# Sums of the read products moved from VectorE to TensorE in the last two bodies of a recurrent kernel

**Trace summary.** One profiled execution on the slowest core, in us unless ns is written; L12 is line 12 of the kernel. 1 busy time (PEld: TensorE's weight loads), 2 busy tenths in 40 slices (PEclk: granted clock), 3 DMA queues, 4 the chain that ended last, 5 costly groups with the idle time before them and its releaser, 6 DMA issues.

```text
span 496.9 us, 6161 instructions
## 1 busy us (share of the span) xinstructions
PE 379.5 (76%) x1343; PEld 224.6 (45%) x1343; DVE 450.4 (91%) x1700; ACT 272.2 (55%) x560; POOL 359.9 (72%) x288
## 2 busy tenths in 40 slices
PE   5879778778779897777878986898876576585626
PEld 2245335344634356453455545453644253164515
DVE  5889999999994997859999999999999999999984
ACT  4475993884798168834774369534643334033322
POOL 3643539929779947997698959996789759833962
PEclk9988999979996897999957997798759555575665
DMA  5233835231942194086405760474228110301233
GB/s 127 33 73 86 169 69 132 61 52 48 192 92 40 52 208 86 21 169 149 75 0 139 148 125 4 116 151 95 32 48 176 43 22 21 85 1 22 65 84 84
DMA packets 158250, 42.20 MB, mean 85 GB/s; under 512 B 141379, under 2 KB 156163, under 8 KB 158214
## 3 DMA queue, kind: packets, MB, share of 16 engines
q1 hardware_dynamic: 156390, 41.36, 39.2%
q10 hardware_dynamic: 1824, 0.46, 0.5%
HBM read 22.40 MB, written 19.14 MB: 84 GB/s over the span
## 4 chain that ended last, share of the span: by engine, by line
DVE 38%; PE 28%; POOL 12%; ACT 12%; issue 6%; DMA 3%; ACTq 1%; SPq 0%; POOLq 0%; DVEq 0%
PE PJ L1947 7%; DVE R L1489 6%; POOL PQ L644 5%; DVE S L1658 4%; DVE MP L1633 4%; DVE D_B L1640 4%; DVE D_B L1648 4%; DVE VP L1577 3%; PE PJ L1959 3%; DVE D_B L1584 3%; PE GATE_B L1985 2%; PE PJ L1950 2%; DVE S L1669 2%; POOL ZR L722 2%; PE UP_B L2029 2%
## 5 line engine op out<-in xcount | busy, mean ns | idle before, releaser
L1947 PE MATMUL PJ<-XC,w_tap 128*128 128x512 f32 x184 | 91.9, 645 | 5.3 <-ACT XC L952 3.3
L644 POOL TENSOR_TENSOR PQ<-S,Q 128x2048 f32<-128x2048 f32 (+4 forms) x25 | 73.7, 2976 | 4.1 <-DVE S L1669 4.1
L1947 PEld LDWEIGHTS PJ<-XC,w_tap 128*128 128x128 f32 x184 | 37.6, 209 | 50.2 <-issue 45.4
L1658 DVE SCALAR_TENSOR_TENSOR S<-S,GA,D_B 128x64 f32<-128x64 f32 x256 | 59.5, 274 | 0.3
L1577 DVE TENSOR_TENSOR VP<-LB,D_B 128x48 f32<-128x48 f32 x256 | 58.1, 227 | 0.4 <-DMA LB<-z_scratch 0.4
L1633 DVE TENSOR_TENSOR MP<-S,K_B 128x256 f32<-128x256 f32 x128 | 53.6, 419 | 3.7
L1648 DVE TENSOR_TENSOR D_B<-K_B,DT 128x256 f32<-128x256 f32 x128 | 54.1, 423 | 1.2
L1640 DVE TENSOR_REDUCE D_B<-MP 128x32 f32<-128x256 f32 x128 | 53.5, 418 | 0.3
L1584 DVE TENSOR_REDUCE D_B<-VP 128x16 f32<-128x48 f32 x256 | 51.7, 202 | 0.1
L2029 PE MATMUL UP_B<-w_gu,XQT 128*128 128x352 f32 x64 | 30.1, 557 | 27.2 <-DVE HID L1448 24.3
L1489 DVE TENSOR_REDUCE R<-PQ 128x256 f32<-128x2048 f32 (+5 forms) x18 | 38.8, 2158 | 8.5 <-POOL PQ L644 7.2
(11 more groups left out here) (263 smaller groups left out, 991.5 us busy)
## 6 DMA issues: line engine op xcount, KB each, us to landing
z_scratch<-ZR SPq DMA_DIRECT2D x8, 768.0 KB, 4.6
LB<-z_scratch SPq DMA_DIRECT2D x8, 768.0 KB, 6.2
OC<-reads_scratch SPq DMA_DIRECT2D x16, 256.0 KB, 3.3
qk_scratch<-ZQ SPq DMA_DIRECT2D x7, 512.0 KB, 4.3
LB<-qk_scratch SPq DMA_DIRECT2D x7, 512.0 KB, 4.4
v_scratch<-ZV SPq DMA_DIRECT2D x8, 256.0 KB, 3.3
LB<-v_scratch SPq DMA_DIRECT2D x8, 256.0 KB, 3.4
reads_scratch<-VH SPq DMA_DIRECT2D x8, 256.0 KB, 3.1
```

Source lines behind the costliest of these rows:

```text
L644: g.tensor_tensor(PQ[x][:, m0:m1, :, 0:HD].rearrange("q m (h j) i -> q (m h) j i", j=HD), S[:, slot:slot + n].rearrange("q m h j i -> q (m ...
L1658: ins = v.scalar_tensor_tensor(S[:, new, hl].rearrange("q j i -> q (j i)"), S[:, slot, hl].rearrange("q j i -> q (j i)"), GA[p][:, hl, m:m ...
L1947: ins = mm(o, w_tap[:, (TAP_OF if c else TAP_OF0)[u], j, :], XC[:, :, j:j + CT], start=(j == 0), stop=(j == TAPS - 1))
```

**Timings so far.**

| | before |
|---|---|
| time, median of 3 runs | 497.17 us (496.21 to 497.72) |
| profiled execution: time / span | 498.96 us / 496.9 us |
| VectorE (DVE) busy | 450.4 us (91%) |
| TensorE (PE) busy | 379.5 us (76%) |
| GpSimd (POOL) busy | 359.9 us (72%) |
| ScalarE (ACT) busy | 272.2 us (55%) |
| chain that ended last, by engine | DVE 38%, PE 28%, POOL 12%, ACT 12% |
| on that chain, `R<-PQ` reductions (L1489) | 6% |
| on that chain, `PQ<-S,Q` multiplies (L644) | 5% |

**Reference program.**

```python
def step(carry, x):
    vec, St = carry
    u, r, c, ca, sa, qt, kt, vt, at, bt = x
    vp = jnp.einsum('bpi,pij->bpj', vec.reshape(b, D // 2, 2), W_block)
    ...
    vec_new = u * rot + r * c
    pred = jnp.einsum('bhij,bhi->bhj', St, kt)
    delta = vt - pred
    S_new = at[..., None, None] * St + bt[..., None, None] * (kt[..., :, None] * delta[..., None, :])
    read = jnp.einsum('bhij,bhi->bhj', S_new, qt)
    return ((vec_new, S_new), (vec_new, read))
...
m = _rmsnorm(reads, rms_m_w).reshape(b, s, D)
vread = _rmsnorm(vec_states, rms_v_w)
s = (jnp.concatenate([m, vread], axis=-1) @ W_out + b_out) * jax.nn.sigmoid(og_in)
...
h = jax.nn.silu(fp4_linear(xn, w_gate)) * fp4_linear(xn, w_up)
g = jax.nn.silu(fp4_linear(h, w_down))
x = x + s * g
```

**Patch.** In bodies 6 and 7 the sums over the read products of chunks 5 and 6 are made by TensorE: products with the identity are added up in PSUM, 8 for the odd steps and 9 for the even, and ScalarE squares the sums out of PSUM and copies them to `R` (`reads_copy`). The last chunk's reads are made in three pieces, pairs 0 to 7, 8 to 12 and 13 to 15. The first two are multiplied by Pool and summed by TensorE. Of the third, VectorE multiplies the odd steps and Pool the even ones, and VectorE sums both. `mean_squares_last` squares only the last piece and then sums all squares at once. The gates of the last chunk alternate between two PSUM banks for the up products (`up_bank`); its first `h_mul` moves into body 6, and the others, `h_scale` and `reads_inv`, come earlier in the last body. In the last body ScalarE makes `h_offset` ahead of the reads' squares, and Pool makes the last chunk's `gates` before the second piece. The last chunk's vector product on TensorE starts ahead of some waits.

```diff
@@ -10,6 +10,8 @@
 EARLY = 13
+MID = 8
+PE_READS = 5
...
@@ -222,6 +224,13 @@
             return PJ[0] if c == NC - 2 else O_B
+
+        def up_bank(c, t):
+            return PJ[1] if c == NC - 1 and t % 2 == 0 else UP_B
+
+        def reads_bank(bank, m0=0, m1=NM):
+
+            return bank[:, :].rearrange("q (x m l) -> q x m l", x=2, l=LO)[:, :, m0:m1, :]
...
@@ -668,30 +677,29 @@
-            def early_odd(ch):
+            def early_reads(ch, m0, m1):
                 c, p = num(ch), ch[1]
-                pool.wait_ge(s["state"], NM * c + EARLY)
+                pool.wait_ge(s["state"], NM * c + m1)
                 pool.wait_ge(s["q_odd"], c + 1)
-                pool.wait_ge(s["rd_red"], 2 * c - 1)
-                reads_times(ch, 1, 0, EARLY, NM * p + 1, s["reads_early"])
-
-            def early_even(ch):
+                pool.wait_ge(s["rd_red"], 2 * c)
+                reads_times(ch, 1, m0, m1, NM * p + 1 + m0, s["reads_early"])
+                reads_times(ch, 0, m0, m1, NM * p + m0, s["reads_early"])
+                own_delta(ch, m0, m1, s["reads_early"], 1)
+
+            def late_even(ch):
+
                 c, p = num(ch), ch[1]
-                pool.wait_ge(s["rd_red"], 2 * c)
-                reads_times(ch, 0, 0, EARLY, NM * p, s["reads_early"])
-                own_delta(ch, 0, EARLY, s["reads_early"], 1)
-
-            def late_reads(ch):
-                c, p = num(ch), ch[1]
-                pool.wait_ge(s["state"], NM * c + NM)
-                reads_times(ch, 1, EARLY, NM, NM * p + 1 + EARLY)
+                pool.wait_ge(s["state"], NM * c + NM - 1)
                 reads_times(ch, 0, EARLY, NM, NM * p + EARLY)
-                own_delta(ch, EARLY, NM, s["reads"], 2)
+                pool.wait_ge(s["delta"], NM * c + NM)
+                own_delta(ch, EARLY, NM, s["reads"], 3)
             def reads_norm(ch):
                 (k, p), c = ch, num(ch)
                 pool.wait_ge(s["rms_inv"], c + 1)
+                if c >= PE_READS:
+                    pool.wait_ge(s["r_copy"], c - PE_READS + 1)
...
@@ -850,14 +858,14 @@
                     reads_norm(prv)
+                    early_reads(ch, 0, MID)
                     finish(prv2)
-                    early_odd(ch)
-                    early_even(ch)
+                    gates(ch)
+                    early_reads(ch, MID, EARLY)
             def after():
                 last = (NC // 2 - 1, 1)
-                late_reads(last)
-                gates(last)
+                late_even(last)
                 finish((NC // 2 - 1, 0))
...
@@ -1122,6 +1130,22 @@
+            def reads_copy(ch, part=None):
+
+                c = num(ch)
+                m0, m1 = ((0, MID), (MID, EARLY))[part] if c == NC - 1 else (0, NM)
+                src = reads_bank(PJ[0] if c < NC - 1 else (GATE_B, UP_B)[part], m0, m1)
+                if c == NC - 1:
+                    act.wait_ge(s["early_red"], 2 * part + 2)
+                else:
+                    act.wait_ge(s["rd_red"], 2 * c + 2)
+                act.wait_ge(s["rms_sum"], c)
+                a.activation(RS[:, :].rearrange("q (x m l) -> q x m l", x=2, l=LO)[:, :, m0:m1, :].rearrange("q x m l -> q x (m l)"),
+                             src.rearrange("q x m l -> q x (m l)"), ACT.Square, scale=HD ** -0.5).then_inc(s["rsq"], 1)
+                act.wait_ge(s["reads"], 6 * c)
+                a.activation(R[:, :, m0:m1, :].rearrange("q x m l -> q x (m l)"), src.rearrange("q x m l -> q x (m l)"), ACT.Copy)\
+                    .then_inc(s["r_copy"], 1)
+
...
@@ -1130,7 +1154,7 @@
             def last_sqrt():
-                act.wait_ge(s["last_sum"], 4)
+                act.wait_ge(s["last_sum"], 2)
...
@@ -1328,7 +1352,10 @@
                         vec_square(prv2)
-                    reads_square(prv)
+                    if c > PE_READS:
+                        reads_copy(prv)
+                    else:
+                        reads_square(prv)
...
@@ -1362,21 +1389,23 @@
                     silu_down(prv)
+                    h_offset(ch)
                     vec_sqrt(prv2)
-                    reads_square(prv)
-                    h_offset(ch)
+                    reads_copy(prv)
                     vec_scale(prv2)
                     reads_sqrt(prv)
-                    vec_square(prv)
                     for t in range(NG):
                         copy_ht(ch, t)
+                    vec_square(prv)
                     silu_down(ch)
                     vec_sqrt(prv)
+                    reads_copy(ch, 0)
+                    vec_scale(prv)
+                    reads_copy(ch, 1)
             def after():
-                last, last2 = (NC // 2 - 1, 1), (NC // 2 - 1, 0)
+                last = (NC // 2 - 1, 1)
                 last_sqrt()
-                vec_scale(last2)
...
@@ -1445,7 +1474,7 @@
                     dve.wait_ge(s["ht_tr"], NG * (c - 1))
-                v.tensor_tensor(HID[ch[1]][:, t * F:(t + 1) * F], SG[t % 2][:, :], UP_B[:, 0:F], MUL).then_inc(s["hmul"], 1)
+                v.tensor_tensor(HID[ch[1]][:, t * F:(t + 1) * F], SG[t % 2][:, :], up_bank(c, t)[:, 0:F], MUL).then_inc(s["hmul"], 1)
...
@@ -1477,18 +1506,35 @@
-            def reads_reduce(ch, x, m0=0, m1=NM):
-
-                c = num(ch)
-                if m1 < NM:
-                    dve.wait_ge(s["reads_early"], 1 if x else 3)
-                else:
-                    dve.wait_ge(s["reads"], 6 * c + (1 if x else 4))
+            def reads_reduce(ch, x):
+
+                c = num(ch)
+                dve.wait_ge(s["reads"], 6 * c + (1 if x else 4))
                 if past(6 * c):
                     dve.wait_ge(s["reads"], 6 * c)
-                ins = v.tensor_reduce(R[:, x, m0:m1, :].rearrange("q m l -> q (m l)"),
-                                      PQ[x][:, m0:m1, :, :].rearrange("q m l i -> q (m l) i"), AX.X, ADD)
-                ins.then_inc(s["rd_red" if m1 == NM else "early_red"], 1)
+                v.tensor_reduce(R[:, x, :, :].rearrange("q m l -> q (m l)"),
+                                PQ[x][:, :, :, :].rearrange("q m l i -> q (m l) i"), AX.X, ADD).then_inc(s["rd_red"], 1)
+
+            def late_odd(ch):
+
+                c, p = num(ch), ch[1]
+                dve.wait_ge(s["state"], NM * c + NM)
+                dve.wait_ge(s["q_odd"], c + 1)
+                dve.wait_ge(s["rd_red"], 2 * c)
+                v.tensor_tensor(PQ[1][:, EARLY:NM, :, 0:HD].rearrange("q m (h j) i -> q (m h) j i", j=HD),
+                                S[:, NM * p + 1 + EARLY:NM * p + 1 + NM].rearrange("q m h j i -> q (m h) j i"),
+                                bcast(Q[p][:, 1, EARLY:NM, :].rearrange("q m (h i) -> q (m h) i", i=HD), 2, HD), MUL)\
+                    .then_inc(s["late_odd"], 1)
+
+            def late_reduce(ch, x):
+
+                c = num(ch)
+                if x:
+                    dve.wait_ge(s["late_odd"], 1)
+                else:
+                    dve.wait_ge(s["reads"], 6 * c + 4)
+                v.tensor_reduce(R[:, x, EARLY:NM, :].rearrange("q m l -> q (m l)"),
+                                PQ[x][:, EARLY:NM, :, :].rearrange("q m l i -> q (m l) i"), AX.X, ADD).then_inc(s["rd_red"], 1)
...
@@ -1506,23 +1552,21 @@
-            def mean_squares_last(ch, part):
-
-                c = num(ch)
-                m0, m1 = ((0, EARLY), (EARLY, NM))[part]
-                dve.wait_ge(*((s["early_red"], 2) if part == 0 else (s["rd_red"], 2 * c + 2)))
-                reads = R[:, :, m0:m1, :].rearrange("q x m l -> q x (m l)")
-                squares = RS[:, :].rearrange("q (x m l) -> q x m l", x=2, l=LO)[:, :, m0:m1, :]
+            def mean_squares_last(ch):
+
+                c = num(ch)
+                dve.wait_ge(s["rd_red"], 2 * c + 2)
+                reads = R[:, :, EARLY:NM, :].rearrange("q x m l -> q x (m l)")
+                squares = RS[:, :].rearrange("q (x m l) -> q x m l", x=2, l=LO)[:, :, EARLY:NM, :]
                 v.scalar_tensor_tensor(squares.rearrange("q x m l -> q x (m l)"), reads, 1.0 / HD, reads, MUL, MUL)\
                     .then_inc(s["last_sq"], 1)
-                dve.wait_ge(s["last_sq"], part + 1)
-                dve.wait_ge(s["reads"], 6 * c)
-                v.tensor_reduce(rq[:, :].rearrange("q (x m h) -> q x (m h)", x=2, h=2)[:, :, 2 * m0:2 * m1],
-                                squares.rearrange("q x m (h j) -> q x (m h) j", j=HD), AX.X, ADD).then_inc(s["last_sum"], 1)
-                sums = rq[:, :].rearrange("q (x m h) -> q x m h", x=2, h=2)[:, :, m0:m1, :]
-                dve.wait_ge(s["last_sum"], 2 * part + 1)
+                dve.wait_ge(s["last_sq"], 1)
+                dve.wait_ge(s["r_copy"], NC - PE_READS + 1)
+                v.tensor_reduce(rq[:, :], RS[:, :].rearrange("q (n j) -> q n j", j=HD), AX.X, ADD).then_inc(s["last_sum"], 1)
+                sums = rq[:, :].rearrange("q (x m h) -> q x m h", x=2, h=2)
+                dve.wait_ge(s["last_sum"], 1)
                 dve.wait_ge(s["st_ready"], c + 1)
```

(101 more changed lines are left out.)

**After the run.** New time over old: 1.0079, so slower.

| | before | after |
|---|---|---|
| time, median | 496.69 us (4 runs) | 501.73 us (500.82 to 502.46, 4 runs) |
| ratio after / before | | 1.0079 (95%: 1.0041 to 1.0116) |
| profiled execution: time / span | 498.96 / 496.9 us | 501.28 / 499.5 us |
| body 6, on VectorE | 53.4 us | 54.1 us |
| body 7, on VectorE | 56.0 us | 52.2 us |

A forecast was written before the change was run, and what follows sets the result against it. The prediction took VectorE to bound the changed stretch, busy 53.25 of 55 us. It put 15 - 2 - 3 - 2 at about 8.5 us of gain, hence 488.7 us, range 483.5 to 494.0 us.

The forecast's parts named there:

- What bounds the kernel: From 420 to 475 us VectorE is busy 53.25 of 55 us; taking work off it there shortens the time.
- 15 us off VectorE: Reductions of the last two bodies, 9.7 us, the last chunk's early ones, 1.88 and 2.10, and 1.3 us of waiting.
- The rest of the change: Last chunk: two up banks for the gates give back perhaps 1 us; a multiply moved to VectorE costs about 0.8.
- the order of TensorE's queue: In the last body, the order in which TensorE takes its work was claimed to be the new limit; no size given.
- the gates' second up bank: The last chunk's gates, with two up banks, give back perhaps 1 us more.
- the late multiply: VectorE takes on one multiply of the last chunk, about 0.8 us.
- the wait before an early reduction: Last chunk: VectorE's 1.3 us of waiting before the second early reduction goes away.
- The price of a sum on TensorE: Last two bodies: 17 products of 256 columns take 9.5 us at the fast clock or 17.6 at the slow one.
- The 34 small products: Last chunk's sums on TensorE: 68 instructions, up to 0.23 us each at the slow clock, so 8 to 15 us.
- The prediction's last sum: Gain over the whole kernel: 15 - 2 - 3 - 2, put at about 8.5 us.
- The waits that follow: VectorE waits some 2 us for body 6's fourth gate, 3 in the last body, about 2 at the final normalisation.
- The strongest way to the other side: TensorE stays at the slow clock: two wide sums cost 16 us more, time about 500 us; slower given 0.05 overall.

**Why the prediction was wrong.**

**The main cause of the measured outcome.** The kernel became slower, 501.7 us against 496.7, because TensorE reads the read products' columns 8 or 9 float32 elements apart, and such a product takes twice as long as one whose columns lie side by side: 0.92 us in place of 0.45 for 256 columns, at a granted clock of 1.00. The sums of the last two bodies and of the last chunk stand in TensorE's queue ahead of work that VectorE waits for, and at this price VectorE waited 5.9, 6.6 and 8.4 us for it, more than the 15 us that were taken off VectorE. With the same instructions in the same places, but columns read side by side (other products are added up, so that kernel computes something else), the time was 485.8 us, 0.9743 of before. Products out of the same tile, added behind all other work of the kernel before, showed the same price: 0.45 us with columns side by side, 0.95 and 0.94 with steps of 8 and 9. When the read products were laid out so that TensorE reads them side by side and the output stays right, the wide sum of the last body took 7.6 us too, but the kernel 500.0 us, since VectorE's ten reductions in the bodies before then read with a large step and went from 2.27 and 2.54 us to 3.81 and 4.14.

**What bounds the kernel (right).** VectorE was busy 53.25 of 55 us in the stretch, and taking its reductions off it does shorten the bodies once nothing else holds it: with the columns side by side body 6 went from 53.4 to 49.4 us and body 7 from 56.0 to 45.3. That is 14.7 us, where the prediction counted 15 us off VectorE; but 5.0 of them came in the kernel with all sums back on VectorE too (52.5 and 51.9 us), from the rest of the change, so the sums themselves gave 9.7. And 2.0 us were lost again at the end, 19.4 us against 17.4: the order of TensorE's queue, which the prediction named as the new limit, did bind in the changed kernel, but with the short sums the end was bound by the store of the last vector states, which SyncE issued 2.4 us late, behind other loads.

**The rest of the change (right in direction, too small).** The prediction put 1 us on the gates' second up bank and charged 0.8 us for the late multiply. With all the sums back on VectorE and the rest kept the kernel took 494.4 us, 4 us faster than before (498.2 us when timed beside it). Of these the prediction had 1.3 us in its 15, the wait before an early reduction, which is gone there; the late multiply took 0.71 us in the changed kernel.

**The price of a sum on TensorE (the step that failed).** The prediction priced 17 products of 256 columns from a product of 512 columns, 1.12 us at the fast clock and 2.07 at the slow one, and got 9.5 or 17.6 us. The row it took has its columns side by side; the new operand has not. The sums measured 15.6 us in body 6 (7.38 and 8.22 on the chain) and 15.7 in body 7, both at a granted clock of 1.00. A sum of 17 products at the speed of side-by-side columns is 7.6 us, so the 9.5 was even somewhat high for the operand that it fitted. The 34 small products were put at 8 to 15 us and took 12.9 (7.96 and 4.97 on the chain); side by side they take 8.1. The range held 12.9 only because it allowed for the slow clock, which was not there: the clock was 1.00 in both. The prediction's last sum is loose as well: 15 - 2 - 3 - 2 is 8, or 8.2 with its 1 us of gain and 0.8 us of cost, and not 8.5.

**The waits that follow (right in place, too small).** The prediction named all three: the fourth gate of body 6 (2 us), the mean squares and output products of the last body (3 us), and the last normalisation (2 us). They were 5.9 us (the third and the fourth gate), 6.6 us (3.3 for the root and 3.3 for the output products), and 8.4 us. Body 6's waits ate the whole 4.8 us of its two reductions; the last one made the end 7.1 us longer, since the sums of the last chunk's middle piece (5.1 us, ended at 484.9) came after the first piece's 8.1 us and the output products in TensorE's queue, while VectorE had been done with its own piece since 477.1.

**The strongest way to the other side (right time, wrong cause).** The prediction had TensorE stay at its slow clock, 16 us more in the two wide sums, and about 500 us. In the sums the clock did the opposite, it was 1.00, and from 420 to 475 us the granted clock went from 0.61 to 0.81, with TensorE busy 49.6 us in place of 36.3. With the sums back on VectorE it was 0.68 there, and with columns side by side 0.88. Behind the last body's wide sum it did fall, to 0.50 from 454 to 465 us, where the side-by-side kernel had 1.00; the 16 instructions of the mean squares took 3.29 us there in place of 2.14. A step of 8 or 9 at the fast clock costs almost what the slow clock would have cost, 15.7 us against 17.6, so the time came out near where that rival put it. That is luck: the two causes happen to raise the price nearly alike.

**What the Trainium skill states of it.** The Trainium skill, "Advanced Engine Details and Errata", section "SBUF Cachelines", states lines of 16 bytes, of which at least two accesses must hit the same one for full speed. The measured products of 256 columns agree: step 2 (two float32 in a line) 0.47 us, step 4 (one in a line) 0.93 us, and step 3 in between at 0.70. The Trainium skill, "SBUF — State Buffer", section "Door 1: The DMA port swizzle (why `[64,N]` ≈ `[32,N]`)", gives 4 float32 as the step that is still free; here a step of 4 paid the full price, and the measurement decides.

**What stays open.** How the loss divides over the three sums was read from the stages and not from kernels with one of them undone. Nor is it shown how much of the gain with side-by-side columns is the clock behind the sums, nor why the granted clock fell behind the slow sum and not behind the fast one. Why a step of 16 (0.89 us) is a little cheaper than one of 8 or 9 was not followed up. A kernel that lays the read products out for TensorE only in the chunks that TensorE sums was not tried. The measurements suggest what it could give: the last body's wide sum at 7.6 us and VectorE's reductions at their old 2.3 and 2.5.

**What to carry to other kernels.**

When a reduction moves to TensorE as products with the identity, price it from a product whose moving operand has the same step: with 256 float32 columns, 4 to 16 elements apart cost about twice the time of columns side by side or 2 apart (0.89 to 0.95 us against 0.45 and 0.47). A layout serves one reader: the layout that made TensorE fast slowed VectorE's reductions by 1.6 to 1.7 times, so the change of layout belongs where the reader changes. And an engine's free time is only free if its queue lets the next one's inputs through: a long sum ahead of a short product that someone waits for costs its whole length. The queue that issues the transfers can do the same: loads ahead of a store on SyncE held the store back by 2.4 us in the kernel with side-by-side columns.

**What the runs showed of the hardware that was not expected.**

- A float32 product of 256 columns at a granted clock of 1.00 took 0.45, 0.47, 0.70, 0.93, 0.95, 0.94 and 0.89 us with steps of 1, 2, 3, 4, 8, 9 and 16 elements.
- From 128 to 80 columns a product side by side got hardly shorter: 0.25 and 0.24 us in a row of products alone, and 0.24 both in the sums (4.04 us for 17). At step 9 the 128 and 80 columns took 0.48 and 0.31.
- Behind 15.5 us in which TensorE was busy all the time at a granted clock of 1.00, with columns 8 or 9 apart, the granted clock was 0.50 from 454 to 465 us. Behind the same sum with columns side by side (7.6 us) it stayed 1.00, in the kernel that sums other products (440.5 to 444 us) and in the one with the new layout (454 to 460 us).
- VectorE's reduction of 2048 elements took 2.27 us with the summed elements side by side and 3.81 us with them 256 elements apart; Pool's multiply of the same size took 4.53 and 4.55 us, whether it wrote side by side or 256 apart.
